# Attention scores on TensorE's row groups: one 64-row product for the turned scores, scores beside the subtractions, 8 KB load rows

**Profiler page.** How to read it: one execution, slowest core, us unless ns; L and a number is a source line. 1 busy time by engine, 2 the same in 40 slices (tenths; PEclk the granted TensorE clock), 3 DMA queues, 4 the chain that set the end, 5 groups by cost and what they waited for, 6 DMA issues and landing times. The chain is left out here.

```text
span 1370.9 us, 45252 instructions
## 1 busy us (share of the span) xinstructions
PE 1057.7 (77%) x17759; PEld 805.2 (59%) x17759; DVE 883.1 (64%) x2194; ACT 662.9 (48%) x1633; POOL 545.5 (40%) x997
## 2 busy tenths in 40 slices
PE   5698897999769997799807999984689974776640
PEld 4377786566447776489803777763368764444430
DVE  5677776555849886643364566757679857973325
ACT  4366575222448785166602455552558774442210
POOL 2566420100457620442164455210577410367860
PEclk9799999999969998899956899997789985885555
DMA  7654401910346503033215443201556421503338
GB/s 227 191 174 150 151 5 35 311 37 1 108 161 219 196 4 140 27 95 87 73 42 193 147 133 127 77 3 62 170 182 200 134 60 49 215 13 53 51 38 306
DMA packets 116638, 159.28 MB, mean 116 GB/s; under 512 B 15632, under 2 KB 93520, under 8 KB 115664
## 3 DMA queue, kind: packets, MB, share of 16 engines
q1 hardware_dynamic: 108240, 146.97, 32.4%
q0 software_dynamic: 8192, 9.45, 3.5%
HBM read 106.76 MB, written 49.59 MB: 114 GB/s over the span
## 5 line engine op out<-in xcount | busy, mean ns | idle before, releaser
L619 DVE TENSOR_REDUCE a_m<-psum 128x4 f32<-128x512 f32 x512 | 328.7, 683 | 138.2 <-PE psum L517 65.5
L661 ACT ACTIVATE a_pt<-psum 128x512 f32<-128x512 f32 x512 | 294.2, 601 | 164.7 <-PE psum L550 160.9
L509 PE MATMUL psum<-t_q,t_k 32*128 32x128 bf16 x4096 | 173.6, 221 | 6.7 <-ACT a_pt L661 3.4
L509 PEld LDWEIGHTS psum<-t_q,t_k 32*128 32x128 bf16 x4096 | 124.5, 95 | 55.4 <-issue 33.6
L559 PE MATMUL psum<-a_pt,v_x 128*32 128x128 f32 x4096 | 146.5, 282 | 6.3 <-issue 5.3
L502 PE MATMUL psum<-t_k,t_q 32*128 32x128 bf16 x2048 | 117.1, 226 | 34.6 <-PEq L311 20.6
L559 PEld LDWEIGHTS psum<-a_pt,v_x 128*32 128x32 f32 x4096 | 108.5, 112 | 23.1 <-issue 9.6
L706 POOL CAST max_parts<-a_m 128x16 bf16<-128x16 f32 x128 | 25.2, 197 | 233.5 <-DVE a_m L619 233.4
L550 PE MATMUL psum<-a_mt,minus_sb 32*128 32x128 bf16 x2048 | 107.7, 220 | 2.4 <-issue 2.1
L502 PEld LDWEIGHTS psum<-t_k,t_q 32*128 32x128 bf16 x2048 | 75.0, 93 | 38.9 <-issue 25.5
L550 PEld LDWEIGHTS psum<-a_mt,minus_sb 32*128 32x128 bf16 x2048 | 78.8, 96 | 17.1 <-issue 4.3
(11 more groups left out here) (282 smaller groups left out, 2580.4 us busy)
## 6 DMA issues: line engine op xcount, KB each, us to landing
t_k<-thirds SPq DMA_DIRECT2D x128, 256.0 KB, 3.8
t_q<-thirds SPq DMA_DIRECT2D x128, 256.0 KB, 4.1
thirds<-gates SPq DMA_DIRECT2D x64, 384.0 KB, 3.2
sum_rows<-zero_row SPq DMA_DIRECT2D x1, 8448.0 KB, 30.7
end_sums<-sum_rows SPq DMA_DIRECT2D x16, 512.0 KB, 10.4
w_up<-in_f_up SPq DMA_DIRECT2D x1, 4096.0 KB, 16.6
slots_x<-zero_row SPq DMA_DIRECT2D x2, 1536.0 KB, 9.9
e_xb<-slots_x SPq DMA_DIRECT2D x48, 64.0 KB
```

The lines of the kernel that those rows point to most:

```text
L509: nc.tensor.matmul(turned_bank[job % 3][:, j * P:(j + 1) * P], keys[r, g % 3, half, j, within(t)], queries[r, g % 3, half, j, within(t)], ...
L619: nc.vector.reduce_max(m[:, t % 2, 4 * r:4 * r + 4], score_bank[job % 3].rearrange("p (h k) -> p h k", h=4), AX).then_inc(maxed, 1)
L661: nc.scalar.activation(pt[:, t % 2, 4 * r:4 * r + 4, :].rearrange("p h q -> p (h q)"), turned_bank[job % 3], ACT.Exp, scale=scale).then_in ...
```

**Starting point.**

| what | before |
|---|---|
| median time | 1379.86 us |
| profiled execution's own time, its span | 1372.67 us, 1370.9 us |
| TensorE, VectorE, ScalarE, GpSimd busy | 1057.7, 883.1, 662.9, 545.5 us |
| granted TensorE clock, mean | 0.856 |
| layer 3's attention, 995 to 1111 us: TensorE, VectorE busy | 107.38, 101.80 us of 116 |
| row maxima, L619, 512 of them | 328.7 us busy, 683 ns each |
| exponentials, L661, 512 of them | 294.2 us busy, 601 ns each |
| turned products, L509, 4096 of them | 173.6 us busy |
| score products, L502, 2048 of them | 117.1 us busy |
| subtractions, L550, 2048 of them | 107.7 us busy |
| loads of pieces, `t_q` and `t_k`, 128 each | 256 KB, 4.1 and 3.8 us to landing |
| stores of pieces, `thirds`, 64 | 384 KB, 3.2 us to landing |

**Computes.**

```python
q = (layernorm(x) @ Wq.T + bq)        # 32 batches, 16 heads, 128 queries, 8
k = (ctx @ Wk.T + bk)                 # the same for keys; v likewise
scores = einsum('bhqd,bhkd->bhqk', q, k)   # scaled in layers 1 to 3
scores = where(mask, scores, NEG)     # layer 0 causal, layer 2 given mask; layers 1 and 3 none
x = x + softmax(scores) @ v @ Wo.T + bo
```

**Patch.** Heads are laid out anew: a block of 64 partitions now holds both halves of the piece combinations of four heads, one in its first 32 partitions and the other in its second 32. A turned score is one 64-row product instead of two 32-row products. Scores use the first 32 partitions of each 64-block. The maxima are placed so that the subtractions use the second 32. In unmasked layers scores and subtractions alternate, and the wait for `mt` stands ahead of the scores of half 0. In masked layers the order is turned scores, scores, masks, subtractions. A load row of one partition is 8 KB contiguous in DRAM rather than two of 4 KB; a key and query group together take 12 loads instead of 8, and 4 stores instead of 2. The wait for a new group stands at the start of the iteration.

```diff
-    for k, (a, b) in enumerate(s.SLOTS[side]):
-        pair = parts[:, a:b + 1:b - a] if b > a else parts[:, a:a + 1].to_broadcast([32, 2, 4 * GN])
-        sp.dma_start(s.rings[side][k::4, g % s.RING].rearrange("p a j n -> p a (j n)"), pair
-                     ).then_inc(s.landed[side][g % s.RING], 16)
+    table, ring, landed = c.thirds[side][g], s.rings[side][:, g % s.RING], s.landed[side][g % s.RING]
+    for k, (first, second) in enumerate(s.SLOTS[side]):
+        if second == first + 1:
+            sp.dma_start(ring[k::4], table[:, first:second + 1].rearrange("b s d f -> b (s d) f")).then_inc(landed, 16)
+        else:
+            for b in range(2):
+                pair = (table[b, first:second + 1:second - first] if second > first
+                        else table[b, first:first + 1].to_broadcast([2, HD, 8 * GN]))
+                sp.dma_start(ring[64 * b + k:64 * b + 64:4], pair).then_inc(landed, 16)
...
-            def turned_head(t, n, j, half):
-                job, r, g = 4 * t + n, rows(TURNED_ROWS[n]), t // GT
-                if j == 0 and half == 0 and job >= 3:
+            def turned_head(t, n, j):
+                job, r, g = 4 * t + n, TURNED_ROWS[n], t // GT
+                if j == 0 and job >= 3:
                     pe.wait_ge(exp_ready, job - 2)
-                nc.tensor.matmul(turned_bank[job % 3][:, j * P:(j + 1) * P], keys[r, g % 3, half, j, within(t)],
-                                 queries[r, g % 3, half, j, within(t)], start=half == 0 and j == 0,
-                                 stop=False)
+                nc.tensor.matmul(turned_bank[job % 3][:, j * P:(j + 1) * P], keys[both(r), g % 3, r // 2, j, within(t)],
+                                 queries[both(r), g % 3, r // 2, j, within(t)], start=j == 0, stop=False)
+
+            def minus_head(t, n, j):
+                job, r = 4 * t + n, TURNED_ROWS[n]
+                last = nc.tensor.matmul(turned_bank[job % 3][:, j * P:(j + 1) * P], c.minus[second(r), 4 * (r // 2) + j, :],
+                                        mt[second(r), t % 2, :], start=False, stop=j == 3)
+                if j == 3:
+                    last.then_inc(st_psum, 1)
...
                 if live(st):
                     for j in range(4):
                         for n in jobs:
-                            turned_head(st, n, j, 0)
+                            turned_head(st, n, j)
+                if not masked and live(st) and half == 0:
+                    pe.wait_ge(mt_ready, st + 1)
                 for j in range(4):
                     for n in jobs:
-                        if live(st):
-                            turned_head(st, n, j, 1)
                         if live(s):
                             last = score_head(s, n, j)
                             if j == 3 and not masked:
                                 last.then_inc(scores, 1)
+                        if live(st) and not masked:
+                            minus_head(st, n, j)
                 if masked:
                     for k in range(4):
                         for n in jobs:
                             if live(s):
-                                last = masks(k, rows(SCORE_ROWS[n]), score_bank[(4 * s + n) % 3], 0, k == 3)
+                                last = masks(k, first(SCORE_ROWS[n]), score_bank[(4 * s + n) % 3], 0, k == 3)
...
-                                masks(k, rows(TURNED_ROWS[n]), turned_bank[(4 * st + n) % 3], 1, False)
+                                masks(k, second(TURNED_ROWS[n]), turned_bank[(4 * st + n) % 3], 1, False)
```

More of the change, by code:

```diff
@@ L240 @@
     SLOTS = (((0, 0), (0, 1), (1, 2), (1, 2)), ((0, 2), (1, 2), (0, 0), (1, 1)))
-    EARLY = 4
+    LOADS, EARLY = (5, 7), 4
     def __init__(self, nc, c, layer, own):
@@ L250, in __init__ @@
         self.rings = tuple(scratch(nc, own, f"t{layer}", dict(
-            q=([P, self.RING, 2, 4, GN], BF16), k=([P, self.RING, 2, 4, GN], BF16))))
+            q=([P, self.RING, 8 * GN], BF16), k=([P, self.RING, 8 * GN], BF16))))
         spare = c.gates.rearrange("p t e -> p (t e)")
@@ L261, in thirds_first @@
     if n >= 2:
-        pool.wait_ge(s.stored[n % 2], 16 * (n // 2))
+        pool.wait_ge(s.stored[n % 2], 32 * (n // 2))
     nc.gpsimd.tensor_copy(s.pieces[:, n % 2, 0, :], whole).then_inc(s.made, 1)
@@ L280, in thirds_store @@
     sp.wait_ge(s.made, s.OPS * (n + 1))
-    sp.dma_start(c.thirds[side][g].rearrange("s m j n -> (m j) s n"), s.pieces[:, n % 2]).then_inc(s.stored[n % 2], 16)
+    for b in range(2):
+        sp.dma_start(c.thirds[side][g, b].rearrange("s d (w n) -> (d w) s n", n=GN), s.pieces[64 * b:64 * b + 64, n % 2]
+                     ).then_inc(s.stored[n % 2], 16)
 def thirds_load(nc, c, s, sp, n, turned_jobs=None):
     side, g = s.jobs[n]
-    sp.wait_ge(s.stored[n % 2], 16 * (n // 2 + 1))
+    sp.wait_ge(s.stored[n % 2], 32 * (n // 2 + 1))
     if g >= s.RING:
         sp.wait_ge(turned_jobs, 4 * GT * (g - s.RING + 1))
-    parts = c.thirds[side][g].rearrange("s m j n -> m s (j n)")
-    for k, (a, b) in enumerate(s.SLOTS[side]):
-        pair = parts[:, a:b + 1:b - a] if b > a else parts[:, a:a + 1].to_broadcast([32, 2, 4 * GN])
-        sp.dma_start(s.rings[side][k::4, g % s.RING].rearrange("p a j n -> p a (j n)"), pair
-                     ).then_inc(s.landed[side][g % s.RING], 16)
+    table, ring, landed = c.thirds[side][g], s.rings[side][:, g % s.RING], s.landed[side][g % s.RING]
[3 more added lines that the diff above has]
+        else:
+            for b in range(2):
+                pair = (table[b, first:second + 1:second - first] if second > first
+                        else table[b, first:first + 1].to_broadcast([2, HD, 8 * GN]))
+                sp.dma_start(ring[64 * b + k:64 * b + 64:4], pair).then_inc(landed, 16)
 def project(nc, c, layer, own):
@@ L466, in attend, with both, first, second @@
     thirds = c.pieces
-    queries, keys = thirds.rings
+    queries, keys = (ring.rearrange("p g (a j n) -> p g a j n", a=2, j=4) for ring in thirds.rings)
     def live(t):
         return 0 <= t < NT
-    def rows(r):
-        return slice(32 * r, 32 * r + 32)
+    def both(r):
+        return slice(64 * (r % 2), 64 * (r % 2) + 64)
+    def first(r):
+        return slice(64 * (r % 2), 64 * (r % 2) + 32)
+    def second(r):
+        return slice(64 * (r % 2) + 32, 64 * (r % 2) + 64)
     def within(t):
@@ L495, in score_head @@
             def score_head(t, n, j):
[L496 to L499, removed]
+                job, r, g = 4 * t + n, SCORE_ROWS[n], t // GT
                 if j == 0 and job >= 3:
                     pe.wait_ge(maxed, job - 2)
-                return nc.tensor.matmul(score_bank[job % 3][:, j * P:(j + 1) * P], queries[r, g % 3, 0, j, within(t)],
-                                        keys[r, g % 3, 0, j, within(t)], start=j == 0, stop=not masked and j == 3)
-            def turned_head(t, n, j, half):
-                job, r, g = 4 * t + n, rows(TURNED_ROWS[n]), t // GT
-                if j == 0 and half == 0 and job >= 3:
-                    pe.wait_ge(exp_ready, job - 2)
-                nc.tensor.matmul(turned_bank[job % 3][:, j * P:(j + 1) * P], keys[r, g % 3, half, j, within(t)],
-                                 queries[r, g % 3, half, j, within(t)], start=half == 0 and j == 0,
-                                 stop=False)
+                return nc.tensor.matmul(score_bank[job % 3][:, j * P:(j + 1) * P], queries[first(r), g % 3, r // 2, j, within(t)],
+                                        keys[first(r), g % 3, r // 2, j, within(t)], start=j == 0, stop=not masked and j == 3)
+            def turned_head(t, n, j):
+                job, r, g = 4 * t + n, TURNED_ROWS[n], t // GT
+                if j == 0 and job >= 3:
+                    pe.wait_ge(exp_ready, job - 2)
+                nc.tensor.matmul(turned_bank[job % 3][:, j * P:(j + 1) * P], keys[both(r), g % 3, r // 2, j, within(t)],
[6 more added lines that the diff above has]
+                    last.then_inc(st_psum, 1)
             def masks(s, r, bank, side, stop):
@@ L522, in fill @@
                 jobs = (2 * half, 2 * half + 1)
+                if half == 0 and live(s) and s % GT == 0:
+                    for landed, loads in zip(thirds.landed, thirds.LOADS):
+                        pe.wait_ge(landed[s // GT % 3], 16 * loads * (s // GT // 3 + 1))
                 if live(st):
@@ L542, in fill @@
                             if live(st):
-                                masks(k, rows(TURNED_ROWS[n]), turned_bank[(4 * st + n) % 3], 1, False)
[L544 to L553, removed]
+                                masks(k, second(TURNED_ROWS[n]), turned_bank[(4 * st + n) % 3], 1, False)
+                    if live(st):
+                        if half == 0:
+                            pe.wait_ge(mt_ready, st + 1)
+                        for j in range(4):
+                            for n in jobs:
+                                minus_head(st, n, j)
             def values(t, f):
```

(24 more changed lines are left out.)

**Predicted.** The prediction took TensorE to bound the masked layers and VectorE to take over as the bound in the unmasked ones. From 1379.86 us, minus 10, minus 7 and 0 for the loads gave about 1363 us, range 1345 to 1380.

**Outcome.** Run time went up by 60.7%.

The kernel after takes 2218.19 us (median of 4, 2213.5 to 2225.05) beside 1381.16 us for the kernel before. The ratio is 1.607, with a 95% interval from 1.601 to 1.614: it is 837 us slower.

What follows compares the result with a forecast made beforehand.

Steps and rivals of the forecast that it cites:

- minus 10 us in the unmasked layers: Layers 1 and 3: eight slots instead of twelve per half tile remove 29 us, about 10 us of it counted.
- minus 7 us in the masked layers: Layers 0 and 2: turned masks and subtractions slip ahead of score masks, saving one 57 ns slot in each of 128 halves.
- the loads' term: Loads of pieces: 8 KB rows may shorten the starts a little, more transfers may take that back; counted as 0.
- The products' terms: TensorE's 64-row turned products and new order: about 10 us saved in unmasked layers and 7 us in masked ones.
- The named way to the other side: Unmasked halves: later scores starve VectorE by three slots, 0.17 us each, giving about 1402 us; slower by over 0.5%: 0.10.

**Why the prediction was wrong.**

The prediction was 1363 us, from a sum of minus 10 us in the unmasked layers, minus 7 us in the masked layers and 0 for the loads. The measured time is 2218.19 us against 1381.16.

**The step that failed is the loads' term.** The prediction said that 8 KB rows may shorten the starts a little, that the greater number of transfers may take it back, and counted 0. It looked at row length and number of transfers, not at how a transfer is spread over the DMA engines. The loss is that term: it measured 856 us (2218.2 beside 1362.2 us), not 0. The new DRAM table `[group, block, piece, dimension, 8 KB]` makes the outermost size of each load's source 2, where it had been 32, and then two of the 16 DMA engines carry all loads. Shown by one edit each way: with the source pattern's outermost size set to 16 in the kernel after, it took 1362.2 us; with size 2 put into the kernel before, that took 2213.0 us. (With these edits the loads bring the wrong rows and the exponentials are scaled down, so the output is wrong, but the transfers, products and their sizes are the same.) Sizes 4 and 8 gave 1598.7 and 1396.1 us. The trace of the kernel after shows it as a DMA share of 0.13 to 0.14 (2/16 is 0.125) at 54 GB/s while loads alone are under way, which is 24 to 26 GB/s for a busy engine, and as a period of 44.1 us for four tiles: at that rate the 1.10 MB that each of two engines has to move in a period take 42 to 46 us. The Trainium skill has the rule on its page "DMA: Bandwidth & Descriptors", section "Why a DMA increments its semaphore by 16 and not by 1": for hardware-generated transfers the number of engines is the largest k up to 16 that divides the size of the slowest dimension that isn't 1 on both sides, and they are the lowest-numbered ones. By that rule every load of the change runs on the same two engines, and the trace agrees, with its share of 0.13 to 0.14. The trace has no row for a single engine, so which two they are was not seen.

**Why so little of it was hidden.** The stores cover all engines (in the microsecond from 1750 to 1751 us the share jumps from 0.14 to 0.81), so a part of each lands behind the queued loads on the two busy ones: 10.8 us to landing in the median and 28.8 at most, before 3.2 and 6.7, and 3.3 and 5.8 in the kernel after with size 16. GpSimd may not cut the next group until the store has landed and waits 507 us for that in all. The maxima of the running tile stand behind that cut in GpSimd's order, so TensorE and VectorE stop as well (448 and 447 us). Thus the loads that run ahead of the tiles still hold up the work on them once per group, through the store that queues behind them, and the four layers' attentions take 294 to 301 us each, whether masked or not.

**The products' terms were right in direction.** With 64-row turned products, scores beside the subtractions, and the loads out of the way (source size 16), the kernel took 1362.2 beside 1385.0 us, 23 us less where 17 were forecast. By first and last row maximum, the masked layers went from 141.9 to 131.0 us and from 164.1 to 160.6 us, 14 us together where 7 were forecast; the unmasked ones from 117.8 to 114.6 and from 116.8 to 110.7 us, 9 us together where 10 were forecast. These stretches come from one execution each. They are not the whole account: the same two executions differ by only 5 us in all (spans of 1365.6 and 1370.9 us; the first is the slowest of its four), since the stretches outside them took 18 us longer, 10.5 us of it between the maxima of layers 1 and 2. The cause of that is open, and so how the 23 us split over the layers is known only roughly. The forecast for the masked layers, one slot of 57 ns in each of 128 halves, was too low for layer 0, at 10.9 us, and right for layer 2, at 3.5. With the kernel before given loads of 8 KB rows and outermost size 16 too, for 1398.4 us, the products with their finer transfers would be worth 36 us instead of 23, so their worth is known to within some 13 us. What was expected for the unmasked ones, that VectorE takes over as the bound, shows in that kernel in part:

```profile
1010.00:1080.00 70.00, 67.91 (x1764) 49.81 (x1752) 67.62 (x161) 58.31 (x146) 53.50 (x123) 1.00 0.73 206
```

In this window of layer 3, VectorE is busy 67.62 of 70 us, before 62.88 in the same window. TensorE's rows have it busy 67.91 us, but its products overlap, so they do not tell which of the two is the bound.

**The named way to the other side was not the one that came.** It was that the scores start later and VectorE starves by three slots in each unmasked half, for 1402 us. With the loads out of the way, VectorE's waits for scores in layer 3 were 10.6 us, and 12.7 us in the kernel before; there was no such cost.

**What to carry to other kernels.**

When a DRAM layout is changed, write down the shape of each transfer's pattern on both sides and look at the outermost size: in this kernel a small one, with 8 KB rows, left most DMA engines out. In a profile this shows as a low DMA share, near k/16 when k engines carry the transfers, together with waits for transfers; a low share is then a sign of a DMA bound, not of its absence. Before believing that a reordering of products failed or succeeded, take the transfers out of the comparison, as the change of the source pattern did here.

**What the runs showed of the hardware.**

In windows of loads, a busy DMA engine moved 24 to 26 GB/s whether two or nearly all of them were busy (54 GB/s at a share of 0.13 to 0.14, 351 GB/s at 0.90). Over all transfers of the queue it moved less, 21 GB/s in the kernels before and after (147 MB in 444 and 434 us of 16 engines) and 19 GB/s with size 16 (494 us). The kernel's time falls with the outermost size of the loads' source down to where the compute engines' work bounds it: 2218, 1599, 1396, 1362 us for 2, 4, 8, 16.

Products on different row groups do not always start in their order of issue. In the kernel before, eight turned products are issued ahead of the first score, yet in the rows of starts a score product runs after four of them: layer 3, timeline (start us, us, line, count):

```profile
...
1043.05 0.23 PE L502 MATMUL psum<-t_k,t_q 32*128 32x128 bf16 x2
1043.09 0.22 PE L509 MATMUL psum<-t_q,t_k 32*128 32x128 bf16 x2
```

And in the kernel after the granted TensorE clock went between its two levels once per period. TensorE did nothing from 1746.6 us on until 1776; the clock was 2.4 GHz (1.00) up to 1749 us and 1.2 GHz (0.50) from 1750 to 1780, and it was back at 1.00 in the window from 1785 to 1790. Over the whole span its mean was 0.715 against 0.856 before. That is a consequence of the waits here: with size 16 in the loads, and no product changed, the mean over the span was 0.854.
